# Order of the first loads, of the weight rounding and of the first products in a transformer block on eight cores

**Profiler page.** How to read it: one execution, slowest core, us unless ns; L and a number is a source line. 1 busy time by engine, 2 the same in 40 slices (tenths; PEclk the granted TensorE clock), 3 DMA queues, 4 the chain that set the end, 5 groups by cost and what they waited for, 6 DMA issues and landing times.

```text
span 99.5 us, 1774 instructions; the slowest of 8 cores (98.5 to 99.5 us)
## 1 busy us (share of the span) xinstructions
PE 87.6 (88%) x664; PEld 60.4 (61%) x664; DVE 64.5 (65%) x141; ACT 69.4 (70%) x93; POOL 19.8 (20%) x30
## 2 busy tenths in 40 slices
PE   4999899798999999999999899799999999996210
PEld 3765776486888788787866565356565565543010
DVE  2387597997796997596352973557869672644610
ACT  5004389999869667567355999999999999980000
POOL 4045069950059980000000000000000000000000
PEclk9999999999999999999999999999999999999965
DMA  3789996000000415000000046004150525010010
GB/s 72 164 210 340 306 343 264 0 0 7 0 0 3 170 41 211 0 3 0 7 0 0 0 160 262 0 7 165 46 211 0 217 109 208 7 56 3 26 35 5
DMA packets 3692, 9.09 MB, mean 91 GB/s; under 512 B 352, under 2 KB 1248, under 8 KB 3424
## 3 DMA queue, kind: packets, MB, share of 16 engines
q1 hardware_dynamic: 3680, 8.94, 26.6%
HBM read 4.22 MB, written 0.52 MB: 48 GB/s over the span
## 4 chain that ended last, share of the span: by engine, by line
PE 66%; DVE 12%; ACT 7%; issue 4%; DMA 3%; POOL 3%; DVEq 0%; POOLq 0%
PE bank L617 31%; PE bank L696 14%; PE bank L678 6%; PE bank L664 4%; PE bank L710 4%; DMA rows<-in_x 3%; ACT probs L517 3%; DVE hf L266 3%; ACT probs L481 2%; PE bank L632 2%; POOL rstd L175 2%; PE bank L577 2%; PE bank L703 2%; DVE o_tok L357 1%; ACT L455 1%
## 5 line engine op out<-in xcount | busy, mean ns | idle before, releaser
L517 ACT ACTIVATE probs<-bank,shift 128x1024 f32<-128x1024 f32 x32 | 32.8, 1119 | 0.3
L696 PE MATMUL bank<-probs,v_aug 128*32 128x256 f32 x256 | 16.9, 384 | 0.5
L499 ACT ACTIVATE bank<-bank,small 128x512 f32<-128x512 f32 x16 | 10.6, 660 | 9.7 <-PE bank L617 9.6
L617 PE MATMUL bank<-up_hi,w_hi 128*128 128x512 f32 x32 | 13.0, 405 | 0.7 <-DVE hf L266 0.7
L617 PE MATMUL bank<-mid_hi,w_hi 128*128 128x512 f32 x32 | 13.0, 407 | 0.0
L617 PE MATMUL bank<-mid_lo,w_hi 128*128 128x512 f32 x32 | 12.6, 394 | 0.0
L617 PE MATMUL bank<-up_lo,w_hi 128*128 128x512 f32 x32 | 12.6, 392 | 0.0
L696 PEld LDWEIGHTS bank<-probs,v_aug 128*32 128x32 f32 x256 | 7.2, 109 | 5.4 <-issue 1.4
L285 DVE TENSOR_TENSOR up_lo<-bank,up_hi 128x512 fp32r<-128x512 f32 x8 | 5.5, 690 | 5.6 <-ACT up_hi L508 5.5
L560 PE MATMUL bank<-mid_lo 128*128 128x512 f32 x20 | 7.5, 545 | 1.5 <-DVE mid_lo L227 1.5
L357 DVE STREAM_TRANSPOSE o_tok<-bank 128x512 f32<-128x512 f32 x8 | 5.7, 710 | 3.8 <-PE bank L696 3.8
(11 more groups left out here) (82 smaller groups left out, 140.4 us busy)
## 6 DMA issues: line engine op xcount, KB each, us to landing
raw<-in_weights SPq DMA_DIRECT2D x2, 1024.0 KB, 11.6
mid_hi<-rows SPq DMA_DIRECT2D x4, 512.0 KB, 3.1
xn_hi<-rows SPq DMA_DIRECT2D x2, 512.0 KB, 2.9
xn_lo<-rows SPq DMA_DIRECT2D x2, 512.0 KB, 2.9
rows<-in_x SPq DMA_DIRECT2D x2, 256.0 KB, 4.1
raw<-in_weights SPq DMA_DIRECT2D x1, 512.0 KB, 6.5
y_sum<-in_xT SPq DMA_DIRECT2D x1, 512.0 KB, 11.0
out_T<-y_sum SPq DMA_DIRECT2D x3, 128.0 KB, 2.7
```

Source lines behind the costliest of these rows:

```text
L499: nc.scalar.activation(hidden_bank(n), hidden_bank(n), ACT.Gelu, scale=scales[:, (2 + layer) * KB + b:(2 + layer) * KB + b + 1]).then_inc( ...
L517: nc.scalar.activation(probs[:, n % E_RING, half].rearrange("p g m -> p (g m)"), score_slot(2 * n + half).rearrange("p g n -> p (g n)"), A ...
L617: last = nc.tensor.matmul(hidden_bank(n), w_hi[:, at + i * HID:at + i * HID + P], h[:, u, i], start=(i == 0 and part == 0), stop=(i == KB ...
L696: last = nc.tensor.matmul(out, v_aug[:, s % 2, h, c, g], probs[:, n % E_RING, g // 2, g % 2, c * POS:(c + 1) * POS], start=(c == 0), stop= ...
```

**Starting point.**

| | before |
|---|---|
| time, median of 3 runs | 101.17 us (100.94 to 101.19) |
| profiled execution, its own time | 101.26 us |
| span of its slowest core (all cores 98.5 to 99.5) | 99.5 us |
| TensorE matmul, busy share of the span | 88% |
| ScalarE | 70% |
| VectorE | 65% |
| GpSimd | 20% |
| chain that ended last, share by TensorE | 66% |

**Computes.**

```python
x = L0_attn_x                                   # (32, 256, 128) float32
xn = _layernorm(x, axis=-1)
x = x + _L0_attn_ref(xn, wq, bq, wu, bu) + _L0_ffn_ref(xn, w1_w, w1_s, w2_w, w2_s, h1_w, h1_s, h2_w, h2_s, w3_w, w3_s)

# attention: q, k and v are the same projection; 16 heads of 8, cut from the flat order of q
q = einsum('bse,oe->bso', xn, wq) + bq;  qh = q.reshape(16, 32, 256, 8)
attn = softmax(einsum('hbqd,hbkd->hbqk', qh, qh) / sqrt(128))
out = einsum('bse,oe->bso', einsum('hbqk,hbkd->hbqd', attn, qh).reshape(32, 256, 128), wu) + bu

# feed-forward, hidden width 512, weights -1, 0 or 1; tlin(a, w, s) = einsum('bsi,oi->bso', a, w) * s
h = silu(tlin(xn, w1_w, w1_s)) * tlin(xn, w2_w, w2_s)
h = gelu(tlin(h, h1_w, h1_s))
h = gelu(tlin(h, h2_w, h2_s))
y = tlin(h, w3_w, w3_s)
```

**Modification.** The first section of weights (W1 and W2, for the up units) is issued second on SyncE's queue, ahead of the second input tile. The later loads on that queue are issued once the first input tile has landed, with the first hidden weights ahead of the second part of the small inputs. The first part of the small inputs (scales and the identity for the transposes) is issued from ScalarE. GpSimd rounds the gate weights after the first power and before the second. ScalarE rounds the silu weights before it makes the first high part. Each up unit runs its two high products first and its two low products after them, and the wait for the low part stands ahead of the low products. VectorE's stream is not changed.

```diff
             sp.dma_start(x_nat[:, 0], x[0]).then_inc(sem["x_loaded0"], 16)
+            load_raw(0)
             sp.dma_start(x_nat[:, 1], x[1]).then_inc(sem["x_loaded1"], 16)
-            sp.dma_start(mem["small"][:, 0:SMALL_A], io["small"][:, 0:SMALL_A]).then_inc(sem["small_a_loaded"], 16)
-            load_raw(0)
+            sp.wait_ge(sem["x_loaded0"], 16)
+            load_raw(1)
             sp.dma_start(mem["small"][:, SMALL_A:SMALL], io["small"][:, SMALL_A:SMALL]).then_inc(sem["small_b_loaded"], 16)
-            load_raw(1)
             sp.dma_start(y_sum[:], io["xT"]).then_inc(sem["xT_loaded"], 16)
             load_raw(2)
             load_raw(3)
...
             pool.wait_ge(sem["const_set"], 1)
-            for u in range(TILES):
+
+            def power(u):
                 pool.wait_ge(sem["var_ready"], u + 1)
                 nc.gpsimd.tensor_tensor(mem["rstd"][:, u], mem["var_eps"][:, u], mem["minus_half"][:], ALU.pow).then_inc(sem["rstd_ready"], 1)
...
+            power(0)
             round_gate_weights()
+            power(1)
             round_weights(1)
...
+            act.dma_start(mem["small"][:, 0:SMALL_A], io["small"][:, 0:SMALL_A]).then_inc(sem["small_a_loaded"], 16)
             act.wait_ge(sem["ones_ready"], 1)
             load_table(ACT.Silu)
+            round_silu_weights()
             xn_high(0)
-            round_silu_weights()
...
                 if b == 0:
                     pe.wait_ge(sem["xn_hi_done"], u + 1)
-                    pe.wait_ge(sem["xn_lo_done"], u + 1)
                 if k >= UP_SLOTS:
                     pe.wait_ge(sem["gated"], k - UP_SLOTS + 1)
-                for half, at in enumerate((W1, W2)):
-                    for n, a in enumerate((xn_hi, xn_lo)):
+                for n, a in enumerate((xn_hi, xn_lo)):
+                    if b == 0 and n == 1:
+                        pe.wait_ge(sem["xn_lo_done"], u + 1)
+                    for half, at in enumerate((W1, W2)):
                         last = nc.tensor.matmul(up_slot(k)[:, half], w_hi[:, at + b * P:at + (b + 1) * P], a[:, u], start=(n == 0), stop=(n == 1))
                 last.then_inc(sem["up_done"], 1)
```

**Effect.** The edit cost 3.4% of the run time.

The kernel after takes 105.04 us (median of 10 runs, 104.0 to 106.6) against 101.3 us before (10 runs in the same comparison): ratio 1.0335, 95% interval 1.0289 to 1.0380, 3.7 us slower. All ratios leave out slow executions, those more than 1.5% above the fastest one of the same kernel or with one die over 1% behind the other at a lower clock.

What follows compares the result with a forecast made beforehand. Bound by a start chain (inputs landing, VectorE, GpSimd, TensorE), not a busy engine: unit two at 13.0 us against near 11.7, so about 1.3 us lost and carried to the end; 102.4 us, range 100.8 to 103.6 us.

Steps and rivals of the forecast that it cites:

- The direction and the mechanism: Start: second tile's statistics precede the first normalisation and wait behind 512 KB of weights; slower, chance 0.74.
- the late tile: Loads at the start: the second input tile lands at 7.7 us (7.0 to 8.6) instead of 5.9 us.
- what follows the normalisation keeps its old durations: Start chain: at durations of before, unit two starts about 5.3 us after the second tile's landing, second normalisation 1.26 us.
- the earlier hidden weights: Later stages, a TensorE chain: hidden weights that come earlier shorten nothing there.
- the forecast of 13.0: Second up unit: starts at 13.0 us, against near 11.7 us before.
- the gain: First up unit: earlier gate rounding and leading high products could end it about 0.9 us earlier, with inputs normalised as before.
- The strongest way to faster: Loads: second tile shares the queue's engines, lands near its old time; 0.9 us kept, 100.3 us; faster 0.17.
- later stages pass a late start on: After the start: later stages are a TensorE chain and carry the loss of about 1.3 us to the end.

**Why the prediction was wrong in its size.**

**Main cause.** The kernel became 3.7 us slower (105.04 against 101.3 us, ratio 1.0335) because the first weights were queued ahead of the second input tile. With this exchange of two loads alone in the kernel before, it took 105.16 us (ratio 1.0412); with everything else of the change kept and only the two loads put back, 101.6 us (ratio 1.0039).

**The direction and the mechanism were right.** The prediction read that the statistics of the second tile stand ahead of the first normalisation in VectorE's stream and that the tile would now land behind 512 KB of weights. The statistics indeed waited for that load until 8.22 us on the slowest core, and the first normalisation moved from 6.92 to 9.01 us. The Trainium skill, in "DMA: Bandwidth & Descriptors", section "Queues, rings and completion order", says that each DMA engine takes the descriptors of a ring in order; the trace agrees, with the weights landed 6.2 us after their issue at 1.18 us, at 7.4 us, and the tile behind them at 8.20 us.

**Mis-sized: the late tile.** The second tile was forecast to land at 7.7 us (7.0 to 8.6), with 5.9 before and nothing to spare. Measured, its statistics started at 7.76 to 8.41 us over the cores, and it landed at 8.20 on the slowest. That nothing was spare before held on two of the eight cores, one of them the core that the page shows. On the other six the second statistics started at 4.91 to 5.40 us with no wait for the load, and VectorE then waited 0.43 to 0.44 us for GpSimd's power. The first normalisation started at 6.21 to 6.92 us over all cores before and at 8.55 to 9.20 after: a mean delay of 2.2 us, where the forecast came to 1.7.

**Failed: that what follows the normalisation keeps its old durations.** The prediction summed the stretch from the tile's landing to the start of the second up unit, 5.3 us, from durations of before. Measured on the slowest core it was 6.4 us (8.20 to 14.58). Two durations had grown by 1.2 us each. TensorE, idle for 2.01 us because its warm-up products ran out before the late tile, was granted 0.50 (1.2 GHz) from about 10.4 to 13.8 us, and six filler products on zeros, which run ahead of the first up unit, took 2.81 us instead of 1.63. The second normalisation took 2.43 us instead of 1.26, as it now coincided with GpSimd's casts of the hidden weights, which had come at 13.28 us, behind it, in the kernel before; the prediction had put the earlier hidden weights at nothing. They lie side by side, so curing one uncovers the other. Within the one traced execution, the stretch from the start of the second statistics to the second up unit took 6.25 us on a core with the low clock alone, 5.93 and 6.21 us on the two where the normalisation collided in full (2.16 and 2.45 us) at full clock, and 6.02 to 6.36 us on the three with both; in the kernel with more warm-up products and with the casts held until the second tile is normalised it took 4.87 us on seven of eight cores. The times show the same: with more warm-up products alone 104.24 us, with the casts held alone 104.98, with both a ratio of 1.0165 (1.0096 to 1.0233) over the two of four executions in which no core's mean clock fell below 0.96.

So of the 2.94 us by which the second up unit started later on the slowest core (14.58 against 11.64), these two costs make 1.49 us (6.36 less 4.87). The late tile makes 2.24 us (8.22 against 5.98), and the new order of rounding and products takes 0.79 off (4.87 against 5.66 in the kernel before). Without the two costs the unit would have started at 13.09 us (8.22 + 4.87), beside the forecast of 13.0; that is luck in part, as a landing 0.5 us later and a stretch 0.4 us shorter than forecast cancel. The times agree with this: of the 3.35%, 1.65% (1.7 us of 101.05, with a wide interval of 1.0 to 2.4) was left with both cured. The last microsecond, by which the median of the time lies above the traced execution, stands in no trace; that a longer low clock makes it is argued from the mean clocks of the runs, not shown.

The Trainium skill, in "TensorE: Matmul & The Clock Gate", Part 1, says that the clock is throttled by default and that activity releases it. The rows agree on the fall and the release, at 1.00 until the gap, 0.50 after it and 1.00 again from 13.8 us with TensorE busy since 9.49; the default they do not show, as the first microsecond stands at 1.00 with TensorE idle. The Trainium skill, in "SBUF — State Buffer", section "SBUF: two separate sides", describes a port pair that VectorE and GpSimd share as an exclusive lock, the loser blocked for a whole instruction; the trace fits it: four pieces of 0.28 us each took 0.6 us beside casts of 0.57 us, and the casts lost nothing. That this lock is what acted here is argued, not shown; that the casts did is shown, for with them held back the normalisation took 1.11 us.

**Nearly right, but not kept: the gain.** The prediction gave the early gate weights and the leading high products about 0.9 us if the inputs kept their time. The step itself gave 0.7: from the start of the first normalisation to the end of the first up unit it took 4.50 to 4.52 us on seven cores before (4.76 on the eighth), and 3.80 to 3.81 on the four cores after whose clock stayed up. The end of that unit on the slowest core before, then both ends of the stretch on one of the four cores after:

```profile
11.05 0.39 PE L593 MATMUL bank<-xn_lo,w_hi 128*128 128x512 f32 x1
```
```profile
8.59 1.11 DVE L250 TENSOR_SCALAR rows<-rows,moments,rstd 128x128 f32<-128x128 f32 x4
...
11.76 0.64 PE L598 MATMUL bank<-xn_lo,w_hi 128*128 128x512 f32 x2
```

But the inputs did not keep their time even with the two loads put back: the first normalisation then started at 6.53 to 7.80 us, behind a first tile that was there later, instead of 6.21 to 6.92. The gate cast also came early enough to run beside it on six of the eight cores, where it took 1.41 to 1.47 us instead of 1.12. On the slowest core the first up product ran at 10.81 us, 0.5 us later than before, and the kernel took 101.6 us, ratio 1.0039.

**The rest.** The strongest way to faster, a tile that lands near its old time, did not happen: none came before 7.7 us in the execution of the kernel after. With the exchange alone in the kernel before, one core had its second statistics at 6.22 us and another at 6.91, but the other six at 7.89 to 8.56, and the slowest core sets the time. That later stages pass a late start on was right: the first hidden product was 2.47 us later (21.82 against 19.35), the span 2.7. The range ended at 103.6 us, short of 105.04, because every term in it went by durations at full clock and without the casts.

**What to carry to other kernels.**

Before a load is moved ahead of another, look up who waits for the one that is moved back, and what stands behind that wait in the same instruction stream. In this kernel a late start was not a mere shift: look at what clock an idle engine was granted after its gap, and at what runs beside each operation at its new time. Where two costs cover the same stretch, test them alone and together, since either alone looks harmless.

**What was not expected of the hardware.**

- The fall of the clock scatters between cores and executions. In one execution of the kernel after, a core that idled 2.01 us fell to 0.50 while one that idled 3.05 us stayed at 1.00; over its executions up to five of eight cores had a mean clock below 0.96, where in the runs of the kernel before that stood beside the experiments none had. As the slowest core sets the time, the time takes the worst of eight.
- On one core, in the kernel with the casts held until the second tile was normalised, the low clock lasted six microseconds (10 to 16 us) although TensorE was busy all the time from 11 us on.
